# The block inverse of a gated delta-rule layer: narrower first products, a reordered X, negated inverses

### What is the reference?

```python
def step(state, ts):
    q_t, k_t, v_t, g_t, b_t = ts
    state = state * g_t[..., None, None]
    kv_mem = jnp.einsum('bhk,bhkv->bhv', k_t, state)
    delta = b_t[..., None] * (v_t - kv_mem)
    state = state + jnp.einsum('bhk,bhv->bhkv', k_t, delta)
    o_t = jnp.einsum('bhk,bhkv->bhv', q_t, state)
    return (state, o_t)
_, core = lax.scan(step, state0, (qs, ks_, vs, ge, bs_))
```

### What does the change do?

In the first two products the operands change places, so that the stationary side has 64 columns instead of 96 and the output 64 rows. X keeps its four blocks in column order 0, 2, 1, 3. The copy into U32b becomes two transposes on VectorE. The copies into Y move from VectorE to ScalarE, with a semaphore of their own; VectorE keeps one transpose into X. GpSimd starts from the negative identity, so all inverses are negated; the sign in the copies of U32b and U64b goes away, and the copies of D0 and D1 take one.

```diff
                     for m in range(4):
-                        ins = mm(bank[5][0:96, m * 64:m * 64 + 64], a_units(it)[:, 4 * bi + m, BLK:P],
-                                 even_blocks(units(X, it, bi)[:, m, :]), start=True, stop=True)
+                        ins = mm(bank[5][0:64, m * 64:m * 64 + 64], units(X, it, bi)[:, m, 0:64],
+                                 blocks_of(a_units(it)[:, 4 * bi + m, :], 1), start=True, stop=True)
                     ins.then_inc(ph0.sem, 1)
...
-                        ins = mm(bank[5][0:96, m * 64:m * 64 + 64], units(Y, it, bi)[:, m, BLK:P],
-                                 U32b[:, m, :], start=True, stop=True)
+                        ins = mm(bank[5][0:64, m * 64:m * 64 + 64], U32b[:, m, :],
+                                 blocks_of(units(Y, it, bi)[:, m, :], 1), start=True, stop=True)
                     ins.then_inc(ph1.sem, 1)
...
-                    wait(pe, x_10, it, 3 * bi + 3)
+                    wait(pe, x_10, it, bi + 1)
...
                     wait(pe, u_64, it, bi + 1)
+                    wait(pe, y_10, it, 2 * bi + 2)
...
-                def take_u32(it, bi):
-                    wait(act, ph1, it, bi)
-                    wait(act, ph0, it, bi + 1)
-                    for r, o in ((0, 0), (64, BLK)):
-                        a(U32b[r + BLK:r + 2 * BLK, :, o:o + BLK], ps[r:r + BLK, :, o:o + BLK], ACT.Copy, scale=-1.0).then_inc(u_32.sem, 1)
+                def take_y10(it, bi):
+                    wait(act, ph1, it, bi + 1)
+                    for r in (BLK, 0):
+                        if r == 0:
+                            wait(act, x_10, it, bi + 1)
+                        a(yu[2 * r:2 * r + BLK, :, 2 * r + BLK:2 * r + 64], ps[r:r + BLK, :, r:r + BLK], ACT.Copy)\
+                            .then_inc(y_10.sem, 1)
...
                 def slot(it):
...
                     norms(i2)
-                    take_u32(it, 0)
                     take_d0(before, 1)
...
                     tap_kq(i3, 0)
+                    take_y10(it, 0)
                     take_u64(it, 0)
...
                     take_d0(it, 0)
-                    take_u32(it, 1)
                     square_core(before, 1)
...
                     take_d1(it, 0)
+                    take_y10(it, 1)
                     take_u64(it, 1)
...
+                def take_u32(it, bi):
+                    wait(dve, ph1, it, bi)
+                    wait(dve, ph0, it, bi + 1)
+                    for r in (0, BLK):
+                        v_.transpose(U32b[2 * r + BLK:2 * r + 64, :, r:r + BLK], ps[r:r + BLK, :, r:r + BLK])\
+                            .then_inc(u_32.sem, 1)
...
-                    v_.tensor_copy(xu[BLK:64, :, 0:BLK], ps[0:BLK, :, 0:BLK]).then_inc(x_10.sem, 1)
-                    v_.transpose(yu[0:BLK, :, BLK:64], ps[0:BLK, :, 0:BLK]).then_inc(x_10.sem, 1)
-                    v_.transpose(yu[64:96, :, 96:P], ps[64:96, :, BLK:64]).then_inc(x_10.sem, 1)
+                    v_.transpose(units(X, it, bi)[BLK:64, :, 0:BLK], ps[0:BLK, :, 0:BLK]).then_inc(x_10.sem, 1)
...
                 def slot(it):
                     bias_j(i2)
+                    take_u32(it, 0)
                     gated(before, 0)
...
                     taps_kq(i3, 1)
+                    take_u32(it, 1)
                     gated(before, 1)
...
-                    own(g_.memset(XI[g * BLK:(g + 1) * BLK, g:g + 36 * 7 + 1:36], 1.0))
+                    own(g_.memset(XI[g * BLK:(g + 1) * BLK, g:g + 36 * 7 + 1:36], -1.0))
```

More of the change, by code:

```diff
@@ L239, in block_kernel @@
         u_32 = Signal(sem("u_32"), 4)
-        x_10 = Signal(sem("x_10"), 6)
+        x_10 = Signal(sem("x_10"), 2)
+        y_10 = Signal(sem("y_10"), 4)
         u_64 = Signal(sem("u_64"), 2)
@@ L266, in a_units, with blocks_of @@
             return AB[:, 4 * it.s:4 * it.s + 4, :].rearrange("p s (c x) -> p (s c) x", c=2)[:, :, 2 * P:3 * P]
-        def even_blocks(m):
-            return m.rearrange("p (a b x) -> p a b x", a=2, b=2)[:, :, 0, :]
+        def blocks_of(m, b):
+            return m.rearrange("p (a b x) -> p a b x", a=2, b=2)[:, :, b, :]
         def v_tile_of(it, bi, c):
@@ L536, in phase2 @@
                         return
-                    wait(pe, x_10, it, 3 * bi + 3)
+                    wait(pe, x_10, it, bi + 1)
                     for m in range(4):
                         ins = mm(bank[5][64:P, m * 64:m * 64 + 64], a_units(it)[:, 4 * bi + m, 64:P],
-                                 units(X, it, bi)[:, m, 0:64], start=True, stop=True)
+                                 blocks_of(units(X, it, bi)[:, m, :], 0), start=True, stop=True)
                     ins.then_inc(ph2.sem, 1)
@@ L818, in silu_z @@
                         .then_inc(z_ev.sem, 1)
-                def take_u32(it, bi):
+                def take_y10(it, bi):
                     if not it.live:
                         return
-                    wait(act, ph1, it, bi)
-                    wait(act, ph0, it, bi + 1)
+                    wait(act, ph1, it, bi + 1)
+                    yu = units(Y, it, bi)
                     ps = bank[5][:, 0:256].rearrange("p (m k) -> p m k", m=4)
-                    for r, o in ((0, 0), (64, BLK)):
-                        a(U32b[r + BLK:r + 2 * BLK, :, o:o + BLK], ps[r:r + BLK, :, o:o + BLK], ACT.Copy, scale=-1.0).then_inc(u_32.sem, 1)
+                    for r in (BLK, 0):
[3 more added lines that the diff above has]
+                            .then_inc(y_10.sem, 1)
                 def take_u64(it, bi):
@@ L833, in take_u64 @@
                     wait(act, ph2, it, bi + 1)
-                    a(U64b[64:P, :, :], bank[5][64:P, 0:256].rearrange("p (m k) -> p m k", m=4), ACT.Copy, scale=-1.0)\
+                    a(U64b[64:P, :, :], bank[5][64:P, 0:256].rearrange("p (m k) -> p m k", m=4), ACT.Copy)\
                         .then_inc(u_64.sem, 1)
@@ L848, in take_d0 @@
                     wait(act, ph4, it, bi + 1)
-                    a(D0[:, bi, :], bank[7][:, 0:2 * P], ACT.Copy).then_inc(d_0.sem, 1)
+                    a(D0[:, bi, :], bank[7][:, 0:2 * P], ACT.Copy, scale=-1.0).then_inc(d_0.sem, 1)
                 def take_d1(it, bi):
@@ L855, in take_d1 @@
                     wait(act, ph6, it, bi + 1)
-                    a(D1[:, :], bank[7][:, 0:2 * P], ACT.Copy).then_inc(d_1.sem, 1)
+                    a(D1[:, :], bank[7][:, 0:2 * P], ACT.Copy, scale=-1.0).then_inc(d_1.sem, 1)
                 def take_core(it, bi):
@@ L1043, in taps_v @@
                     older_taps(cbuf[:, 1, :, :], ps, cv[:, vt, :], vt, v_tp, it).then_inc(v_cv.sem, 1)
+                def take_u32(it, bi):
+                    if not it.live:
+                        return
+                    wait(dve, ph1, it, bi)
+                    wait(dve, ph0, it, bi + 1)
+                    ps = bank[5][:, 0:256].rearrange("p (m k) -> p m k", m=4)
+                    for r in (0, BLK):
+                        v_.transpose(U32b[2 * r + BLK:2 * r + 64, :, r:r + BLK], ps[r:r + BLK, :, r:r + BLK])\
+                            .then_inc(u_32.sem, 1)
                 def take_x10(it, bi):
@@ L1047, in take_x10 @@
                         return
-                    xu, yu = units(X, it, bi), units(Y, it, bi)
                     ps = bank[5][:, 0:256].rearrange("p (m k) -> p m k", m=4)
                     wait(dve, ph1, it, bi + 1)
-                    v_.tensor_copy(xu[BLK:64, :, 0:BLK], ps[0:BLK, :, 0:BLK]).then_inc(x_10.sem, 1)
-                    v_.transpose(yu[0:BLK, :, BLK:64], ps[0:BLK, :, 0:BLK]).then_inc(x_10.sem, 1)
-                    v_.transpose(yu[64:96, :, 96:P], ps[64:96, :, BLK:64]).then_inc(x_10.sem, 1)
+                    v_.transpose(units(X, it, bi)[BLK:64, :, 0:BLK], ps[0:BLK, :, 0:BLK]).then_inc(x_10.sem, 1)
                 def scaled_v(it, bi):
@@ L1105, in diagonal_blocks @@
                     wait(dve, l_out, it, 16 * NQ)
-                    for q in range(3):
+                    for q, place in ((0, 0), (1, 2), (2, 1)):
                         pp = slice(q * BLK, (q + 1) * BLK)
-                        v_.transpose(X[pp, uu, pp], Y[pp, uu, pp]).then_inc(y_dg.sem, 1)
+                        v_.transpose(X[pp, uu, place * BLK:(place + 1) * BLK], Y[pp, uu, pp]).then_inc(y_dg.sem, 1)
                 def slot(it):
```

### Where does the old version spend its time?

How to read it: one execution, slowest core, us unless ns; L and a number is a source line. 1 busy time by engine, 2 the same in 40 slices (tenths; PEclk the granted TensorE clock), 3 DMA queues, 4 the chain that set the end, 5 groups by cost and what they waited for, 6 DMA issues and landing times. The chain is left out here.

```text
span 2369.9 us, 43348 instructions
## 1 busy us (share of the span) xinstructions
PE 2148.0 (91%) x13764; PEld 1631.6 (69%) x13764; DVE 1405.1 (59%) x2557; ACT 1378.8 (58%) x3307; POOL 1293.5 (55%) x4298
## 2 busy tenths in 40 slices
PE   2569999999999999999999999999999999995894
PEld 1247777777777777777777777777777777774473
DVE  5346666666666666666666666666666666654211
ACT  3356666666666666666666666666666666642121
POOL 1175666566565665666655665666666666640202
PEclk8679999999999999999999999999999999997997
DMA  1222222222222222222222222222222222113124
GB/s 41 87 62 47 55 57 52 55 57 59 57 52 59 57 48 58 53 63 53 56 54 56 49 52 58 59 50 59 57 54 57 50 61 55 46 21 109 54 86 130
DMA packets 267378, 138.86 MB, mean 59 GB/s; under 512 B 214832, under 2 KB 233232, under 8 KB 267024
## 3 DMA queue, kind: packets, MB, share of 16 engines
q1 hardware_dynamic: 239760, 64.79, 12.4%
q10 hardware_dynamic: 25856, 67.11, 10.1%
q0 software_dynamic: 1536, 4.20, 0.6%
HBM read 110.62 MB, written 25.43 MB: 57 GB/s over the span
## 5 line engine op out<-in xcount | busy, mean ns | idle before, releaser
L1225 POOL TENSOR_TENSOR tmpL<-AL,XL 128x60 f32<-128x60 f32 (+24 forms) x1984 | 556.4, 280 | 587.8 <-DMA AL<-a_blocks 437.3
L1229 POOL TENSOR_TENSOR XL<-XL,tmpL 128x60 f32<-128x60 f32 (+24 forms) x1984 | 574.8, 290 | 155.3
L1024 DVE SCALAR_TENSOR_TENSOR cbuf<-bank,ckq,cbuf 128x510 f32<-128x510 f32 (+2 forms) x384 | 286.7, 747 | 98.1 <-ACT cbuf L773 88.8
L1024 DVE SCALAR_TENSOR_TENSOR cbuf<-bank,cv,cbuf 128x510 f32<-128x510 f32 (+2 forms) x384 | 286.1, 745 | 18.8 <-ACT cbuf L800 8.1
L1108 DVE STREAM_TRANSPOSE X<-Y 32x256 f32<-32x256 f32 x192 | 83.3, 434 | 336.7 <-DMA Y<-x_blocks 332.6
L614 PE MATMUL bank<-wo,zs 128*128 128x256 f32 x1024 | 245.7, 383 | 1.1 <-DVE zs L1081 0.9
L1019 DVE TENSOR_TENSOR AB<-E,bank 128x1024 f32<-128x1024 f32 (+1 forms) x256 | 231.7, 946 | 5.9 <-PE bank L511 3.6
L773 ACT ACTIVATE cbuf<-bank,ckq 128x512 f32<-128x512 f32 x128 | 87.8, 686 | 240.2 <-PE bank L415 228.3
L415 PE MATMUL bank<-xnT,wkq 128*128 128x512 f16 x768 | 191.1, 386 | 15.4 <-DVE cbuf L1024 13.4
L614 PEld LDWEIGHTS bank<-wo,zs 128*128 128x128 f32 x1024 | 184.8, 190 | 21.3 <-issue 1.5
L415 PE MATMUL bank<-xnT,wz 128*128 128x512 f16 (+1 forms) x816 | 197.2, 379 | 1.7 <-issue 1.7
(11 more groups left out here) (183 smaller groups left out, 4403.8 us busy)
## 6 DMA issues: line engine op xcount, KB each, us to landing
GB<-g_rows ACTq DMA_DIRECT2D x64, 512.0 KB, 4.8
AL<-a_blocks ACTq DMA_DIRECT2D x64, 512.0 KB
a_blocks<-AB SPq DMA_DIRECT2D x256, 32.0 KB, 1.7
x_blocks<-XL SPq DMA_DIRECT2D x64, 128.0 KB, 5.8
Y<-x_blocks SPq DMA_DIRECT2D x256, 32.0 KB, 2.1
AB<-in_W SPq DMA_DIRECT2D x12, 352.0 KB, 3.9
wst<-in_Wkq SPq DMA_DIRECT2D x16, 256.0 KB, 2.6
wst<-in_Wv SPq DMA_DIRECT2D x16, 256.0 KB, 2.5
```

Of the source, the lines that this page charges most:

```text
L1024: ins = v_.scalar_tensor_tensor(out=c, in0=ps[:, :, 0:S - d], scalar=taps[:, 3 - d:4 - d], in1=c, op0=ALU.mult, op1=ALU.add)
L1225: g_.tensor_tensor(t, a_blk[:, j, j + 1:BLK].unsqueeze(1).to_broadcast([P, k, m]), XL[:, r, 0:k, j].unsqueeze(2).to_broadcast([P, k, m]), ...
L1229: ins = g_.tensor_tensor(o, o, t, ALU.subtract)
```

### How long did it take before?

| | |
|---|---|
| median of 3 runs | 2380.71 us (2372.6 to 2381.66) |
| profiled execution | 2371.66 us, span 2369.9 us |
| TensorE busy | 2148.0 us, 91% |
| VectorE busy | 1405.1 us, 59% |
| ScalarE busy | 1378.8 us, 58% |
| GpSimd busy | 1293.5 us, 55% |
| granted TensorE clock, 600 to 1000 us | 0.93 of full speed |

### What did the forecast say?

The prediction took TensorE to bound the kernel: 13 us saved and 19 us of stall gave +6 us, mostly absorbed by waits for inverses, as was much of the gain, hence no change: 2380 us, range 2362 to 2396.

### Did it help?

Run time went up by 0.9%.

The changed kernel takes 2400.31 us (median of 7 runs, 2390.25 to 2406.2) against 2378.74 us for the kernel before (7 runs, 2372.6 to 2381.66). The ratio is 1.009, with a 95% interval of 1.0069 to 1.0112: 0.9% slower, some 21.6 us.

A forecast was written before the change was run, and what follows sets the result against it.

The forecast's parts named there:

- no change: Whole kernel: gain and stall leave a few microseconds either way, 2380 us; chance of same 0.55, faster 0.23, slower 0.22.
- The narrow products save 13 us: TensorE's first two products, 64 instead of 96 stationary columns: 0.05 us less per group, four groups a slot, 13 us at most.
- The second product stalls about 0.3 us: Second half of a slot: VectorE's transposes stand behind three convolution taps, so TensorE stalls 0.3 us a slot, at most 19.
- way to slower: Second half: the delayed gate product makes the stall exceed 0.3 us in every slot, +13 us, about 2394 us; slower 0.22.
- The slots that wait for inverses absorb most of the stall: The stall lies behind the point where A blocks leave, so the 39 slots waiting for inverses absorb most of it.
- The other moved copies have slack, the negations cost nothing: Other moved copies (Y's on ScalarE) have over a microsecond of slack; the negated signs cost nothing.

### Why was the prediction wrong?

I forecast no change, 2380 us (2362 to 2396); the kernel takes 2400.31 us.

**The main cause** is that VectorE now sets the pace in the second half of each slot. The two transposes into U32b stand behind three convolution taps, and the gate product behind the transposes; TensorE waits for both, and its stretch from the second half's start to the sums took 13.04 us where it took 12.47. Moving only the copies, behind the taps, in the old kernel made it 0.56% slower (interval 0.34 to 0.79); giving the changed kernel back its 96 columns, with the copies still late, recovered nothing (ratio to the old kernel 1.0098, against 1.009). Within the second half the late copies are the larger cost: alone they lengthened it by 0.48 us a slot, the narrow products alone by 0.17.

**Under that lies a second cause of its own, the narrow shape.** With the copies and the gate product put ahead of the taps, the wait for the copies vanished, and the kernel was still 0.67% slower than the old one. Narrowing the products in the old kernel, with no copy moved, cost 0.52% (0.34 to 0.70). Only with both undone did the second half return to 12.49 us and the time to within 0.30% (0.02 to 0.59).

**The costs don't add**, and their shares can't be given as two numbers. The times alone don't show this: 0.56% and 0.52% make 1.08%, which lies within the interval of the 0.9% measured together (0.69 to 1.12). The undoing shows it. With the copies early, going back to 96 columns shortened the second half from 12.67 to 12.49 us; with the copies late it left 13.05 us for 13.04, and the group ahead of the second product, in which TensorE waits for the copies, took 0.86 us in the mean in place of 0.77. While the copies are late, the narrow groups' extra time passes within that wait; when the copies come early, it shows.

Point by point:

- *The narrow products save 13 us.* This step failed, in sign. I took the 0.05 us between the starts of a wide and of a narrow group and multiplied. The narrow group does take 0.60 us in place of 0.65, but the group ahead of it grew from 0.45 to 0.54 us and the one behind it from 0.44 to 0.50 (in the mean over the slots from 0.44 to 0.54 and from 0.44 to 0.49). The net is about 0.1 us lost for each of the two groups of the second half, which took 12.64 us against 12.47 with the narrowing alone. The loss is overlap: a wide group's first load of stationary columns started 0.11 us ahead of its first product, beside the products of the group ahead, and a narrow group's started at the same time as its product (1239.81 us), as did that of the wide group behind it. The old trace had the warning, in groups I did not compare. The six steps of a projection, ahead of a 64-column and of a 128-column group (start, length, line, tile):

```profile
1219.98 1.46 PE L415 MATMUL bank<-xnT,wkq 128*128 128x512 f16 x6
1221.37 0.68 PE L539 MATMUL bank<-X,AB 128*64 128x64 f32 x8
...
1230.53 1.46 PE L415 MATMUL bank<-xnT,wv 128*128 128x512 f16 x6
1231.83 0.61 PE L568 MATMUL bank<-D,AB 128*128 128x128 f32 x4
```

  1.39 us to the start of the narrow L539, 1.30 us to the start of the wide L568: 0.09 us for the change of shape, in rows of the old kernel. The Trainium skill, page "TensorEngine Tiling (Array Packing)", section "Key Properties", says that a change of the tiling mode, not merely of the tile, drains TensorE. The trace fits this, though no row of it names a mode: at both edges of a narrow group no load ran beside the products ahead of it, and 96 columns among 128 had no such loss (0.44 us ahead of the group and 0.45 behind it).
- *The second product stalls about 0.3 us.* The mechanism was right and the size short. The copies ended when forecast, but the gate product behind them is late by the same amount, and the output product waits for it in turn: with the late copies alone the second half grew by 0.48 us. The forecast named this as its way to slower, at 0.4 us.
- *The slots that wait for inverses absorb most of the stall.* This step failed, and with it the forecast of no change. With the late copies alone TensorE lost 64 x 0.48 = 31 us in the second half, and its wait for the inverses fell from 70.3 to 57.3 us, by 13. Of the other 18, 16 reached the end (2391.77 us against 2375.35). The way back gave the same share: with the copies put ahead of the taps in the changed kernel, its second half shrank by 64 x 0.37 = 24 us, and the wait rose by 11, from 67.3 to 78.5 us. What is absorbed depends on the slots that do not wait for inverses: there a stall of TensorE counts in full. By start-to-start times, the slots that end in such a wait (34 of 52 before and after) lengthened from 31.85 to 32.03 us in the mean, those that do not (18) from 31.19 to 31.82 us. In the changed kernel still less was absorbed: its wait was 67.3 us, 3 us less than before. The rest of the change (the Y copies on ScalarE, the order of X, the signs) goes with a longer wait. At 96 columns it was 70.0 us with that rest and late copies, against 57.3 in the old kernel with late copies; 84.2 with that rest and early copies, against 70.3; and at 64 columns with early copies 78.5 against 70.8. These are single profiled runs, and the cause is open.
- *The other moved copies have slack, the negations cost nothing.* With late copies and narrow shape both undone, and the moved Y copies, the new order of X and the signs still in place, TensorE's second half matches the old kernel's to 0.02 us, so there they cost nothing. For the whole slot this is not shown: in that run the wait for the inverses was 84.2 us, 14 us more than before, and 0.30% of time was left over. That is barely clear of zero, and what carries it stays open.

### What carries over to other kernels?

Cost a narrower matrix product with its neighbours: compare the start-to-start times of the groups ahead of and behind a shape that the trace already has, since the shape's own rows show only the saving. When a copy moves to another engine, add up that engine's chain in front of it and everything that now stands behind it, and do not count on a wait elsewhere to swallow the stall, unless every repetition has that wait. Two costs in one stretch can hide each other: undoing one at a time here returned 0.2% and nothing, undoing both 0.6%.

### What was unexpected of the hardware?

Loads of stationary columns shrink less than their number. From 96 to 64 columns, two thirds, one load of the second product fell from a median of 165 ns to 138 ns, 84%, and its product from 248 to 222 ns. The Trainium skill, page "TensorE: Matmul & The Clock Gate", section "LDWEIGHTS (loading the stationary operand)", has a load's time in proportion to the column count; the measured loads follow it only in part.

The four transfers that send the A blocks out took longer to issue at times: about 1.8 us as a rule, and 3.03 us in the slot of the changed kernel around 1236 us (timeline of SyncE's queue: start, length).

```profile
1235.93 3.03 SPq L349 DMA_DIRECT2D a_blocks<-AB  x4
```

Where that happens, the reload for GpSimd is issued 3.7 to 4.7 us after the blocks leave and not 3.1. Counting issues of over 2.4 us between 300 and 2000 us, it happened in 8 of 54 slots before, in 8 of 53 with the narrowing or the late copies alone, and in 14 to 16 of 53 in the changed kernel and the three variants of it, though the queue's instructions are the same in all. It lies on the chain of the inverses: from the blocks' leaving to the reload it is 3.43 us in the mean in the changed kernel and 3.29 before, 0.14 us a slot or 9 us over 64 slots. So it may be part of the longer wait for inverses that the rest of the change goes with, and of what is left over when both causes are undone. That was not tried.
